# An interaction tower on one core: step 0's factors spread by TensorE, W2 turned earlier, replicas on one queue, gathers moved

## The chip, the cores and the metric

One core of a Trainium2 chip. The time is the device time of the whole program in microseconds. Its engines, as the profile names them: PE is TensorE (PEld its weight loads), DVE is VectorE, ACT is ScalarE, POOL is GpSimd, SP is SyncE, which here only issues transfers. ACT and POOL also issue transfers. An engine that issues a transfer spends its own time on it; this kernel's engines work through their instructions in the order written, and wait at semaphores.

## The reference, cut to what matters

```python
e = stack([tbl_f[ids[:, f]] for f in range(39)], axis=1)       # 512 x 39 x 16, 39 tables of 1000 to 125000 rows
X0 = Xi = e
for W, b in ((W0, b0), (W1, b1), (W2, b2)):                     # W: 128 x (39 * fields of Xi)
    Xi = einsum('hjk,bjd,bkd->bhd', W.reshape(128, 39, -1), X0, Xi) + b[None, :, None]
    res.append(Xi.sum(axis=2))                                  # 512 x 128 each
h = concatenate(res + [dense_ctx], axis=1)                      # 512 x 400
h = maximum(h @ W_top1 + b_top1, 0); h = maximum(h @ W_top2 + b_top2, 0)
y = h @ W_top3                                                  # 512 x 1
```

All is float32. Layer 0 multiplies each pair of the 39 fields, layer 1 each of the 39 fields with each of 128 maps; of layer 2 only the sum over the 16 dimensions is wanted.

## The kernel before, in words

The 512 examples go in 4 chunks of 128 (`CH`); a chunk is 4 steps (`SPC`) of 32 examples, each with N = 512 columns (32 examples x 16 dimensions); a step is 4 tiles (`TPS`) of 128 columns. So there are 16 steps and 64 tiles.

**Embeddings.** POOL fetches one field of one chunk (128 rows of 64 B) per indirect DMA into `emb` (L255), 39 per chunk, two chunks being held. Chunk 0 is fetched ahead of everything; the others are spread behind the sums of given tiles (`GATHERS`, L49). For each step TensorE transposes 16 slices (`turn_emb`, L312), and ACT copies the result to `x0_sb` (`copy_emb`, L560) with 58 rows: the 39 fields and the first 19 again (`wrap`, L553). `EMB_TILE` (L51) says in which tile that happens. Four further transposes (`turn_x0p`, L319) give x0 with the columns on the partitions.

**Layer 0.** The pairs are taken by distance: field j times field j + d. Three distances (`DPT`) stand one above the other on 117 partitions, so 20 distances are seven groups. For each step `load_rep` (L206) makes 8 tiles of replicas with DMAs from SBUF to SBUF, each of 39 rows: number 0 has x0 three times, number 1 + t the rows moved by the three distances of group t. These are 23 DMAs. In steps 0 and 1 the odd numbers go through ACT's queue, the even ones through SP's; from step 2 all go through SP's. VectorE multiplies number 0 with number 1 + t into `z_ring` (L479), TensorE multiplies that with W0 (L329) and adds up the seven in PSUM bank `acc0`. ACT and VectorE make head and tail of x1 from it (L576, L485).

**Layer 1.** For each tile TensorE makes 10 banks (`y_bank`, L345 to L347, three matmuls each); ACT (banks 2, 5, 8) and VectorE (the others) scale each field's part with x0 into `prod`, four banks of PSUM being in use in turn. The first VectorE instruction of a tile is L505. POOL adds up the products (`add_up`, L265 to L272), and TensorE multiplies the sum with blocks of x0 (L354). Tile t + 2 may overwrite the buffer when the sum of tile t is made. The layer-0 products of step s + 1 stand within step s: on VectorE behind banks 15 to 18 and 25 to 27 of the step's 40.

**The start.** W0, W1 and W2 are transposed by TensorE in groups of up to four through the four `y_ps` banks (L302) and copied by ACT (L546). Before tile 0 the order on TensorE is: W0, W1, x0 of step 0, W2, `turn_x0p(0)`, the seven layer-0 products. ACT has between x0's copy and W2's copies its half of the replica DMAs:

```python
                if g == W0_TURNS + W_TURNS:
                    wrap(0)
                    copy_emb(0)
                    act.wait_ge(x0_made, 1)
                    for t in range(1, 1 + NT0, 2):
                        load_rep(act, 0, t)
                copy_turned(g)
```

The same stands in tile 0 for step 1 (L638 to L641).

Of the kernel before, what the change touches and what calls it, by code (L numbers as in the profile page):

```python
# [48 lines left out]
GATHERS = [(0, 0, 128, None), (1, 0, 128, range(0, 12)), (2, 0, 128, range(12, 24)), (3, 0, 128, range(24, 38))]  # L49

EMB_TILE = {1: 0, 2: 2, 3: 6, 4: 12, 5: 14, 6: 17, 7: 21, 8: 25, 9: 29, 10: 33, 11: 37, 12: 42, 13: 45, 14: 49, 15: 53}  # L51
# [47 lines left out]
def build(nc, dense_ctx, ids, tables, w_top1, b_top1, w_top2, b_top2, w_top3, w0, b0, w1, b1, w2, b2,  # L99
          ident_in, mask_in, out):  # L100
    ctx = ExitStack()
    with ctx:
# [33 lines left out]
        idx = sb("idx", [P, len(GATHERS), NF], I32)  # L136
# [4 lines left out]
        prod = sb("prod", [P, 2, PROD, H])  # L141
        x2_p = sb("x2_p", [P, X2_RING, H])
# [63 lines left out]
        def load_rep(eng, s, t):  # L206

            first = DPT * max(t - 1, 0)
            for i in range(min(DPT, ND - first)):
                row = first + i if t > 0 else 0  # L210
                eng.dma_start(rep[i * NF:(i + 1) * NF, s % 2, t], x0_sb[row:row + NF, s % 2]).then_inc(ld_rep[s % 2][t], 16)  # L211
# [4 lines left out]
        def _(sp):  # L216
            def load_idx(g):
                c, r0, r1, _ = GATHERS[g]
                sp.dma_start(idx[0:r1 - r0, g], ids[c * P + r0:c * P + r1]).then_inc(ld_idx0 if g == 0 else ld_idx, 16)

            load_idx(0)
            sp.dma_start(w0_raw, w0).then_inc(ld_w0, 16)
            for g in range(1, len(GATHERS)):
                load_idx(g)
# [9 lines left out]

            for s in range(STEPS):
# [16 lines left out]
        def _(pool):  # L252
            def gather(g, f):
                c, r0, r1, _ = GATHERS[g]
                pool.indirect_dma_start(  # L255
                    out=emb[r0:r1, c % 2, f, :], out_offset=None, in_=tables[f],
                    in_offset=bass.IndirectOffsetOnAxis(ap=idx[0:r1 - r0, g, f:f + 1].bitcast(U32), axis=0)
                ).then_inc((gathered_lo if f < WRAP else gathered_hi)[g], 16)
# [15 lines left out]
            pool.wait_ge(ld_idx0, 16)  # L274
            for g, (_, _, _, tiles) in enumerate(GATHERS):
                if tiles is None:
                    for f in range(NF):
                        gather(g, f)
            pool.wait_ge(ld_idx, 16 * (len(GATHERS) - 1))
            for t in range(TILES):  # L280
                add_up(t)
                for g, first, last in gathers_at(t):
                    c, _, r1, _ = GATHERS[g]
                    if first == 0 and c >= 2:

                        pool.wait_ge(emb_turned, SPC * (c - 2) + r1 // BS)
                    for f in range(first, last):
                        gather(g, f)

        @block.tensor  # L290
        def _(pe):
# [88 lines left out]

            for t in range(TILES):
                s, g = divmod(t, TPS)
                for k in range(BANKS):
# [57 lines left out]
        def _(dve):  # L441
            dve.wait_ge(ld_w0, 16)
# [23 lines left out]
            def l0_products(s, t):  # L466
                n = NT0 * s + t
                if t == 0:
                    dve.wait_ge(ld_rep[s % 2][0], 16 * DPT * (s // 2 + 1))
                dve.wait_ge(ld_rep[s % 2][1 + t], 16 * min(DPT, ND - DPT * t) * (s // 2 + 1))  # L470
# [8 lines left out]
                nc.vector.tensor_tensor(z_ring[0:r, n % Z_RING], rep[0:r, s % 2, 0], rep[0:r, s % 2, 1 + t],  # L479
# [56 lines left out]
        def _(act):  # L536
# [13 lines left out]
            def wrap(g):  # L550
                c, r0, r1, _ = GATHERS[g]
                act.wait_ge(gathered_lo[g], 16 * WRAP)
                nc.scalar.activation(emb[r0:r1, c % 2, NF:ROWS_X0], emb[r0:r1, c % 2, 0:WRAP], ACT.Copy).then_inc(wrapped, 1)  # L553
# [139 lines left out]
```

## Time and profile before

| | |
|---|---|
| time, 3 runs | 771.46 us median (771.38 to 771.52) |
| profiled execution | 770.56 us, its span 768.5 us, mean granted clock 0.953 |
| PE busy | 682.5 us, 89% of the span |
| DVE busy | 559.0 us, 73% |
| POOL busy | 439.3 us, 57% |
| ACT busy | 347.5 us, 45% |
| chain that ended last | PE 73%, DVE 11%, POOL 8%, issue 3%, ACTq 3% |
| DMA | 38.86 MB, mean 51 GB/s |

The span is cut into 40 slices of 19.2 us:

```profile
PE   1324589999769999989999999999999999999998
DVE  2302468899848999887989549898989898989600
ACT  1302154645434646354555326374636363636302
POOL 6750057888837788885777717853535444445500
PEclk9755979999969999999999999999999999999999
```

A digit is the busy share of a slice in tenths, for PEclk the TensorE clock that was granted, 10 tenths being 2.4 GHz and 5 being 1.2. "ACTq" is ACT's queue of transfers, the time in which it issues them. In rows of the trace "[2.70 <-DMA emb...]" is the idle time of the engine before the instruction and what ended it.

### The profile page before, as it was taken

What the parts mean: (1) busy time and instruction counts of PE and PEld (TensorE: products, weight loads), DVE (VectorE), ACT (ScalarE), POOL (GpSimd) and SP (SyncE); (2) the same over time, 40 slices, a digit from 0 to 9 for tenths busy, and PEclk for the clock granted to TensorE, in tenths of its full rate; (3) what the DMA queues carried; (4) which work ended last, traced back from release to release, by engine and by line L of the source; (5) the groups of instructions that cost most, each with busy time, mean ns of one, the idle gap of its engine ahead of it and who ended that gap; (6) DMA issues with size and microseconds to landing.
All of it is one profiled execution on the core that took longest, in us unless ns stands there. A gap on an engine that the chain in (4) does not pass through costs nothing.

```text
span 768.5 us, 10565 instructions
## 1 busy us (share of the span) xinstructions
PE 682.5 (89%) x2889; PEld 499.3 (65%) x2889; DVE 559.0 (73%) x1931; ACT 347.5 (45%) x1047; POOL 439.3 (57%) x416
## 2 busy tenths in 40 slices
PE   1324589999769999989999999999999999999998
PEld 1223367777556767667777777676777776777573
DVE  2302468899848999887989549898989898989600
ACT  1302154645434646354555326374636363636302
POOL 6750057888837788885777717853535444445500
PEclk9755979999969999999999999999999999999999
DMA  8113213030013230303030300301130304000000
GB/s 323 7 14 88 75 23 95 8 96 8 3 52 85 65 98 5 99 4 87 15 82 20 88 11 4 98 1 46 57 91 10 88 14 134 23 1 0 1 1 0
DMA packets 28701, 38.86 MB, mean 51 GB/s; under 512 B 10241, under 2 KB 13505, under 8 KB 28386
## 3 DMA queue, kind: packets, MB, share of 16 engines
q1 hardware_dynamic: 22074, 29.97, 13.7%
q10 hardware_dynamic: 1576, 6.94, 2.6%
q0 software_dynamic: 4992, 1.29, 2.1%
q8 instruction: 23, 0.38, 0.2%
q14 instruction: 36, 0.29, 0.1%
HBM read 8.77 MB, written 0.00 MB: 11 GB/s over the span
## 4 chain that ended last, share of the span: by engine, by line
PE 73%; DVE 11%; POOL 8%; issue 3%; ACTq 3%; DMA 1%; ACT 1%; DVEq 0%; POOLq 0%
PE y_ps L345 16%; PE y_ps L347 15%; PE y_ps L346 15%; PE acc L329 12%; DVE prod L511 8%; POOL emb L255 6%; PE z_ps L361 4%; PE g_ps L354 3%; ACTq L211 3%; PE y_ps L411 2%; PE turn_x L312 2%; DVE x_tail L485 1%; DVE z L489 1%; DMA emb<-in_tbl,idx 1%; POOL prod L265 1%
## 5 line engine op out<-in xcount | busy, mean ns | idle before, releaser
L511 DVE SCALAR_TENSOR_TENSOR prod<-y_ps,x_p,prod 128x128 f32<-128x128 f32 x1600 | 437.3, 342 | 90.3 <-PE y_ps L347 87.8
L610 ACT ACTIVATE prod<-y_ps,x_p 128x128 f32<-128x128 f32 x768 | 219.0, 368 | 287.5 <-PE y_ps L347 287.0
L345 PE MATMUL y_ps<-w_head,x_head 128*128 128x512 f32 (+1 forms) x640 | 310.2, 485 | 15.4 <-ACT prod L610 9.1
L265 POOL TENSOR_TENSOR prod<-prod 128x896 f32<-128x896 f32 x64 | 135.5, 2117 | 229.9 <-DVE prod L511 229.4
L347 PE MATMUL y_ps<-w_head,x_tail 128*128 128x512 f32 (+1 forms) x640 | 252.0, 394 | 0.0
L346 PE MATMUL y_ps<-w_tail,x_head 128*128 128x512 f32 (+1 forms) x640 | 251.4, 393 | 0.0
L255 POOL DMA_INDIRECT emb<-in_tbl,idx x156 | 157.2, 1008 | 43.8 <-issue 33.3
L345 PEld LDWEIGHTS y_ps<-w_head,x_head 128*128 128x128 f32 x640 | 121.9, 191 | 72.8 <-issue 21.1
L346 PEld LDWEIGHTS y_ps<-w_tail,x_head 128*128 128x128 f32 x640 | 122.6, 191 | 45.9 <-issue 23.3
L347 PEld LDWEIGHTS y_ps<-w_head,x_tail 128*128 128x128 f32 x640 | 121.9, 191 | 26.6
L329 PE MATMUL acc<-z_ring,w_tiles 117*128 117x512 f32 (+1 forms) x224 | 113.7, 593 | 0.0
L479 DVE TENSOR_TENSOR z_ring<-rep 117x512 f32<-117x512 f32 (+1 forms) x112 | 76.9, 698 | 41.9 <-DMA rep<-x_sb 37.3
L583 ACT ACTIVATE x_blk<-x_p,mask 128x156 f32<-128x156 f32 x128 | 69.3, 602 | 11.0 <-issue 11.0
L267 POOL TENSOR_TENSOR prod<-prod 128x384 f32<-128x384 f32 x64 | 65.5, 1023 | 5.0
L269 POOL TENSOR_TENSOR prod<-prod 128x256 f32<-128x256 f32 x64 | 49.2, 769 | 5.0
L312 PE MATMUL turn_x<-ident,emb 32*58 32x32 f32 x256 | 16.3, 216 | 39.0 <-DMA emb<-in_tbl,idx 39.0
L329 PEld LDWEIGHTS acc<-z_ring,w_tiles 117*128 117x128 f32 (+1 forms) x224 | 42.1, 190 | 9.6 <-issue 2.9
L354 PE MATMUL g_ps<-x_blk,x_p 128*128 128x320 f32 x128 | 44.8, 432 | 0.0
L312 PEld LDWEIGHTS turn_x<-ident,emb 32*58 32x58 f32 x256 | 14.5, 143 | 46.4 <-DMA emb<-in_tbl,idx 40.1
L595 ACT ACTIVATE g_sum<-g_ps 128x320 f32<-128x320 f32 x64 | 30.7, 479 | 13.9 <-PE g_ps L354 10.9
L361 PE MATMUL z_ps<-g_sum,w_tiles 128*128 128x256 f32 x156 | 35.2, 380 | 0.5 <-ACT g_sum L595 0.5
L560 ACT ACTIVATE x_sb<-turn_x 58x512 f32<-58x512 f32 x16 | 16.8, 1052 | 40.9 <-PE turn_x L312 40.9
(49 smaller groups left out, 287.1 us busy)
## 6 DMA issues: line engine op xcount, KB each, us to landing
rep<-x_sb SPq DMA_DIRECT2D x346, 78.0 KB
g_sum<-in_L_rec_W ACTq DMA_DIRECT2D x2, 2496.0 KB, 15.0
emb<-in_tbl,idx POOLq DMA_INDIRECT x156, 2.4
rep<-x_sb ACTq DMA_DIRECT2D x22, 78.0 KB
rep<-in_W_top SPq DMA_DIRECT2D x1, 768.0 KB, 4.9
z_ring<-in_L_rec_W SPq DMA_DIRECT2D x1, 760.5 KB, 11.6
rep<-in_W_top SPq DMA_DIRECT2D x1, 512.0 KB, 5.5
bias_top<-in_b_top SPq DMA_DIRECT2D x6, 0.5 KB
```

Of the source, the lines that this page charges most:

```text
L255: pool.indirect_dma_start(out=emb[r0:r1, c % 2, f, :], out_offset=None, in_=tables[f], in_offset=bass.IndirectOffsetOnAxis(ap=idx[0:r1 - r ...
L265: nc.gpsimd.tensor_tensor(buf[:, 0:7], buf[:, 0:7], buf[:, 7:14], ALU.add).then_inc(pool_done, 1)
L329: mm = pe.matmul(acc0[:], w0_tiles[0:r, t], z_ring[0:r, n % Z_RING], start=t == 0, stop=t == NT0 - 1)
L345: pe.matmul(dst, head, wh, start=True, stop=False)
L346: pe.matmul(dst, head, wt, start=False, stop=False)
L347: pe.matmul(dst, tail, wh, start=False, stop=True).then_inc(y_ready, 1)
L354: pe.matmul(g_ps[:, 0:NG * GB], x2_p[:, t % X2_RING], x0_blk[:, s % 2, g].rearrange("p j b -> p (j b)"), start=True, stop=True).then_inc(g ...
L361: mm = pe.matmul(z2_ps[:, half * HALF_B:(half + 1) * HALF_B], w2_tiles[:, j], g_sum[:, j, :], start=j == 0, stop=j == NF - 1)
L479: nc.vector.tensor_tensor(z_ring[0:r, n % Z_RING], rep[0:r, s % 2, 0], rep[0:r, s % 2, 1 + t], ALU.mult).then_inc(z_ready, 1)
L511: nc.vector.scalar_tensor_tensor(lane, src, x0_scalar(t, j), lane, ALU.mult, ALU.add).then_inc(dve_done, 1)
L583: ins = nc.scalar.activation(x0_blk[:, s % 2, :, 0:NF, b_], x0_p[:, s % 3], ACT.Copy, scale=mask[:, b_:b_ + 1])
L610: nc.scalar.activation(prod[:, t % 2, i], y_ps[(t * BANKS + k) % SLOTS][:, m * H:(m + 1) * H], ACT.Copy, scale=x0_scalar(t, j)).then_inc(a ...
```

## The change

- The indices come by one DMA for all chunks; POOL waits for it. `GATHERS` now says for each chunk how many fields are fetched ahead of the tiles and in which tiles the rest is: chunk 0 all, chunk 1 22 ahead and 17 in tiles 0 to 7, chunk 2 in tiles 10 to 23 (before 12 to 23), chunk 3 in tiles 24 to 37 (as before).
- `EMB_TILE`: step 4 in tile 10 (before 12), step 5 in 13 (before 14). Step 1's transposes stand between layer 0 of step 0 and tile 0, its ACT copy behind `x1_heads(0)`; `turn_x0p(1)` stays in tile 0.
- W2 is transposed right behind W1, ahead of x0.
- In step 0 the replicas 0 to 5 (`SPREAD` = 5) come from TensorE: a matmul of `x0_sb` with a picking matrix `pick` (columns of the identity, built by VectorE in the memory of `prod`) puts the moved rows on 117 partitions of a PSUM bank. ACT copies the first to `rep`; VectorE reads the others from PSUM. Replicas 6 and 7 come by five DMAs.
- All replica DMAs go through SP's queue.

```diff
-GATHERS = [(0, 0, 128, None), (1, 0, 128, range(0, 12)), (2, 0, 128, range(12, 24)), (3, 0, 128, range(24, 38))]
-
-EMB_TILE = {1: 0, 2: 2, 3: 6, 4: 12, 5: 14, 6: 17, 7: 21, 8: 25, 9: 29, 10: 33, 11: 37, 12: 42, 13: 45, 14: 49, 15: 53}
+GATHERS = [(NF, range(0)), (22, range(0, 8)), (0, range(10, 24)), (0, range(24, 38))]
+
+EMB_TILE = {1: 0, 2: 2, 3: 6, 4: 10, 5: 13, 6: 17, 7: 21, 8: 25, 9: 29, 10: 33, 11: 37, 12: 42, 13: 45, 14: 49, 15: 53}
+
+SPREAD = 5
...
-        idx = sb("idx", [P, len(GATHERS), NF], I32)
+        idx = sb("idx", [P, CH, NF], I32)
+        pick = prod[0:ROWS_X0, 0].rearrange("p a h -> p (a h)")[:, 0:(1 + SPREAD) * DPT * NF].rearrange(
+            "p (b j) -> p b j", j=NF)
...
+        def diagonals(first, step, n):
+
+            cols = ident[0:ROWS_X0, first:first + NF]
+            return bass.AP(tensor=cols.tensor, offset=cols.offset, dep_tracking_offset=cols.dep_tracking_offset,
+                           ap=[cols.ap[0], [step, n], cols.ap[1]])
+
+        def rep_loads(s, t):
+
+            return s // 2 + 1 - (1 if s % 2 == 0 and t <= SPREAD else 0)
...
+            sp.dma_start(idx[:], ids.rearrange("(c p) f -> p c f", p=P)).then_inc(ld_idx, 16)
...
-                for t in range(0, 1 + NT0, 2 if s < 2 else 1):
-                    load_rep(sp, s, t)
+                for t in range(0 if s > 0 else 1 + SPREAD, 1 + NT0):
+                    load_rep(s, t)
...
-            pool.wait_ge(ld_idx0, 16)
-            for g, (_, _, _, tiles) in enumerate(GATHERS):
-                if tiles is None:
-                    for f in range(NF):
-                        gather(g, f)
-            pool.wait_ge(ld_idx, 16 * (len(GATHERS) - 1))
+            pool.wait_ge(ld_idx, 16)
+            for c in range(2):
+                for f in range(GATHERS[c][0]):
+                    gather(c, f)
             for t in range(TILES):
                 add_up(t)
-                for g, first, last in gathers_at(t):
-                    c, _, r1, _ = GATHERS[g]
-                    if first == 0 and c >= 2:
-
-                        pool.wait_ge(emb_turned, SPC * (c - 2) + r1 // BS)
+                for c, first, last in gathers_at(t):
+                    if first == 0:
+
+                        pool.wait_ge(emb_turned, SPC * (c - 1))
                     for f in range(first, last):
-                        gather(g, f)
+                        gather(c, f)
...
-                    turn_emb(0)
                     pe.wait_ge(ld_w2, 16)
                 turn_weights(g)
+            pe.wait_ge(w_copied, len(turns))
+            pe.wait_ge(w_tailed, W_TURNS)
+
+            def spread_rows(t):
+
+                if t > SLOTS - 1:
+                    pe.wait_ge(z_ready, t - SLOTS + 1)
+                dst = y_ps[0 if t == 0 else 1 + (t - 1) % (SLOTS - 1)][0:DPT * NF, :]
+                pe.matmul(dst, pick[:, t * DPT:(t + 1) * DPT, :].rearrange("p b j -> p (b j)"), x0_sb[:, 0],
+                          start=True, stop=True).then_inc(rows_spread, 1)
+
+            turn_emb(0)
+            pe.wait_ge(x0_made, 1)
+            pe.wait_ge(pick_made, 2)
+            for t in range(SLOTS):
+                spread_rows(t)
             turn_x0p(0)
             for t in range(NT0):
                 l0_product(0, t)
-            pe.wait_ge(w_copied, len(turns))
-            pe.wait_ge(w_tailed, W_TURNS)
+                if SLOTS + t <= SPREAD:
+                    spread_rows(SLOTS + t)
+            turn_emb(1)
...
+            dve.wait_ge(ld_ident, 16)
+            nc.vector.tensor_copy(pick[:, 0:DPT], diagonals(0, 0, DPT)).then_inc(pick_made, 1)
+            nc.vector.tensor_copy(pick[:, DPT:], diagonals(0, 1, SPREAD * DPT)).then_inc(pick_made, 1)
...
-                    dve.wait_ge(ld_rep[s % 2][0], 16 * DPT * (s // 2 + 1))
-                dve.wait_ge(ld_rep[s % 2][1 + t], 16 * min(DPT, ND - DPT * t) * (s // 2 + 1))
+                    wait(dve, ld_rep[s % 2][0], 16 * DPT * rep_loads(s, 0))
+                wait(dve, ld_rep[s % 2][1 + t], 16 * min(DPT, ND - DPT * t) * rep_loads(s, 1 + t))
+                factors = rep[:, s % 2, 1 + t]
+                if s == 0 and t < SPREAD:
+                    dve.wait_ge(first_made, 1)
+                    dve.wait_ge(rows_spread, t + 2)
+                    factors = y_ps[1 + t % (SLOTS - 1)]
...
-                nc.vector.tensor_tensor(z_ring[0:r, n % Z_RING], rep[0:r, s % 2, 0], rep[0:r, s % 2, 1 + t],
+                nc.vector.tensor_tensor(z_ring[0:r, n % Z_RING], rep[0:r, s % 2, 0], factors[0:r, :],
...
-                if g == W0_TURNS + W_TURNS:
-                    wrap(0)
-                    copy_emb(0)
-                    act.wait_ge(x0_made, 1)
-                    for t in range(1, 1 + NT0, 2):
-                        load_rep(act, 0, t)
                 copy_turned(g)
+            wrap(0)
+            copy_emb(0)
+            act.wait_ge(rows_spread, 1)
+            nc.scalar.activation(rep[0:DPT * NF, 0, 0], y_ps[0][0:DPT * NF, :], ACT.Copy).then_inc(first_made, 1)
             copy_x0p(0)
             act.wait_ge(ld_const, 16 * 5)
             x1_heads(0)
+            copy_emb(1)
...
-                        if tile == t and k == ACT_BANKS[0]:
+                        if tile == t and k == ACT_BANKS[0] and s_ > 1:
                             copy_emb(s_)
-                            if s_ == 1:
-                                act.wait_ge(x0_made, 2)
-                                for r in range(1, 1 + NT0, 2):
-                                    load_rep(act, 1, r)
                         if tile == t and k == ACT_BANKS[-1]:
                             copy_x0p(s_)
-                        if tile == t + 1 and k == ACT_BANKS[-1] and group_of(s_) > group_of(s_ - 1):
-                            wrap(group_of(s_))
+                        if tile == t + 1 and k == ACT_BANKS[-1] and s_ % SPC == 0:
+                            wrap(s_ // SPC)
```

## Rows read from the trace of the kernel before

**Rows 1.** Instructions in order of time, 0 to 62 us: start, length, engine, line, count, [idle before].
```profile
2.94 1.09 POOL L255 DMA_INDIRECT emb<-in_tbl,idx  x1 [2.49 <-DMA idx<-in_ids]
...
50.54 0.94 POOL L255 DMA_INDIRECT emb<-in_tbl,idx  x1 [0.30 <-issue]
52.97 1.06 PE L312 MATMUL turn_x<-ident,emb 32*58 32x32 f32 x16 [26.16 <-DMA emb<-in_tbl,idx]
...
54.06 1.05 ACT L560 ACTIVATE x_sb<-turn_x 58x512 f32<-58x512 f32 x1 [25.65 <-PE turn_x L312]
```

**Rows 2.** Instructions in order of time, 62 to 82 us, ACT and PE.
```profile
66.77 3.25 ACT L546 ACTIVATE w_tiles<-y_ps 128x512 f32<-128x512 f32 x6 [11.67 <-issue]
67.42 5.17 PE L302 MATMUL y_ps<-ident,g_sum 128*128 128x128 f32 x23 [9.80 <-ACT w_tiles L546]
...
73.10 6.30 PE L329 MATMUL acc<-z_ring,w_tiles 117*128 117x512 f32 x14
...
81.11 0.47 PE L345 MATMUL y_ps<-w_head,x_head 128*128 128x512 f32 x1 [1.72 <-DVE x_tail L485]
```

**Rows 3.** Instructions in order of time, PE, from 98 us.
```profile
98.42 0.69 PE L345 MATMUL y_ps<-w_head,x_head 128*128 128x384 f32 x1 [9.05 <-ACT prod L610]
```

**Rows 4.** Instructions in order of time, DVE: first one of tiles 0, 4, 8, 12, 16, 24, 28.
```profile
82.09 0.35 DVE L505 SCALAR_TENSOR_TENSOR prod<-y_ps,x_p,b_rows 128x128 f32<-128x128 f32 x1 [0.53 <-PE y_ps L347]
...
132.62 0.34 DVE L505 SCALAR_TENSOR_TENSOR prod<-y_ps,x_p,b_rows 128x128 f32<-128x128 f32 x1
...
170.43 0.35 DVE L505 SCALAR_TENSOR_TENSOR prod<-y_ps,x_p,b_rows 128x128 f32<-128x128 f32 x1
...
206.56 0.34 DVE L505 SCALAR_TENSOR_TENSOR prod<-y_ps,x_p,b_rows 128x128 f32<-128x128 f32 x1
...
258.39 0.34 DVE L505 SCALAR_TENSOR_TENSOR prod<-y_ps,x_p,b_rows 128x128 f32<-128x128 f32 x1
...
334.02 0.34 DVE L505 SCALAR_TENSOR_TENSOR prod<-y_ps,x_p,b_rows 128x128 f32<-128x128 f32 x1
...
376.18 0.34 DVE L505 SCALAR_TENSOR_TENSOR prod<-y_ps,x_p,b_rows 128x128 f32<-128x128 f32 x1
```

**Rows 5.** Instructions in order of time, PE and POOL, around 217 and 345 us.
```profile
217.73 1.06 PE L312 MATMUL turn_x<-ident,emb 32*58 32x32 f32 x16 [10.14 <-DMA emb<-in_tbl,idx]
...
342.83 0.94 POOL L255 DMA_INDIRECT emb<-in_tbl,idx  x1 [0.30 <-issue]
...
345.17 1.02 PE L312 MATMUL turn_x<-ident,emb 32*58 32x32 f32 x16 [2.70 <-DMA emb<-in_tbl,idx]
```

**Rows 6.** Stretches: length, PE, PEld, DVE, ACT, POOL busy (count), clock, DMA share, GB/s.
```profile
55.00:67.40 12.40, 2.63 (x13) 2.22 (x11) 2.71 (x4) 0.73 (x3) 0.00 (x0) 0.50 0.54 135
73.00:73.50 0.50, 0.50 (x3) 0.34 (x3) 0.00 (x0) 0.41 (x2) 0.00 (x0) 0.83 0.00 0
103.50:104.00 0.50, 0.50 (x3) 0.40 (x2) 0.00 (x0) 0.37 (x2) 0.50 (x1) 0.61 0.00 0
349.00:350.00 1.00, 1.00 (x4) 0.77 (x4) 0.98 (x4) 0.00 (x0) 0.69 (x2) 0.68 0.35 94
```

**Rows 7.** Index load (chain); lines L246 (dense_ctx) and L539 (W2); PE from 17 us.
```profile
0.75 1.92 DMA idx<-in_ids
...
DMA to landing us min/median/max: 5.3/5.3/5.3
...
DMA to landing us min/median/max: 18.2/18.2/18.2
...
23.29 3.51 PE L302 MATMUL y_ps<-ident,g_sum 128*128 128x128 f32 x23 [1.02 <-DVE w_tail L462]
```

**Rows 8.** Instructions in order of time, POOL and DVE, from 106 us.
```profile
106.78 1.32 POOL L255 DMA_INDIRECT emb<-in_tbl,idx  x1 [0.31 <-issue]
...
106.60 0.68 DVE L479 TENSOR_TENSOR z_ring<-rep 117x512 f32<-117x512 f32 x1
```

**Rows 9.** Line L211, 110 to 135 us: length min/median/max in ns, first and last start.
```profile
L211 SPq DMA_DIRECT2D rep<-x_sb x23: 743/743/752, 116.1 to 133.4; - x23
```

More of the change, by code:

```diff
@@ L76 @@
 PROD = ACT_PER_TILE + LANES
-def group_of(s):
-    c, r = s // SPC, s % SPC * BS
-    return next(g for g, (gc, r0, r1, _) in enumerate(GATHERS) if gc == c and r0 <= r < r1)
 def gathers_at(t):
-    for g, (_, _, _, tiles) in enumerate(GATHERS):
-        if tiles is not None and t in tiles:
-            i = t - tiles.start
-            yield g, NF * i // len(tiles), NF * (i + 1) // len(tiles)
+    for c, (done, tiles) in enumerate(GATHERS):
+        if t in tiles:
+            i, n = t - tiles.start, NF - done
+            yield c, done + n * i // len(tiles), done + n * (i + 1) // len(tiles)
 def wait(eng, sem, value):
@@ L159, in build @@
                                                            sem("ld_top"), sem("ld_dense"))
-        ld_idx0, ld_idx = sem("ld_idx0"), sem("ld_idx")
+        ld_idx = sem("ld_idx")
         ld_ident = sem("ld_ident")
-        gathered_lo = [sem(f"gathered_lo{g}") for g in range(len(GATHERS))]
-        gathered_hi = [sem(f"gathered_hi{g}") for g in range(len(GATHERS))]
-        wrapped = sem("wrapped")
+        gathered_lo = [sem(f"gathered_lo{g}") for g in range(CH)]
+        gathered_hi = [sem(f"gathered_hi{g}") for g in range(CH)]
+        wrapped, rows_spread, first_made = sem("wrapped"), sem("rows_spread"), sem("first_made")
+        pick_made = sem("pick_made")
         ld_rep = [[sem(f"ld_rep{q}_{t}") for t in range(1 + NT0)] for q in range(2)]
@@ L204, in x0_scalar @@
             return x0_p[:, (t // TPS) % 3, t % TPS, j:j + 1]
[L206 to L211, printed above, removed]
+        def diagonals(first, step, n):
[4 more added lines that the diff above has]
+            return s // 2 + 1 - (1 if s % 2 == 0 and t <= SPREAD else 0)
         block = ctx.enter_context(nc.Block())
@@ L233, in _, with load_rep @@
                 sp.dma_start(bias_top[:, t:t + 1], b_.rearrange("(p o) -> p o", o=1)).then_inc(ld_dense, 16)
+            def load_rep(s, t):
+                first = DPT * max(t - 1, 0)
+                for i in range(min(DPT, ND - first)):
+                    row = first + i if t > 0 else 0
+                    sp.dma_start(rep[i * NF:(i + 1) * NF, s % 2, t],
+                                 x0_sb[row:row + NF, s % 2]).then_inc(ld_rep[s % 2][t], 16)
             for s in range(STEPS):
@@ L252, in _, with gather @@
         def _(pool):
-            def gather(g, f):
-                c, r0, r1, _ = GATHERS[g]
+            def gather(c, f):
                 pool.indirect_dma_start(
-                    out=emb[r0:r1, c % 2, f, :], out_offset=None, in_=tables[f],
-                    in_offset=bass.IndirectOffsetOnAxis(ap=idx[0:r1 - r0, g, f:f + 1].bitcast(U32), axis=0)
-                ).then_inc((gathered_lo if f < WRAP else gathered_hi)[g], 16)
+                    out=emb[:, c % 2, f, :], out_offset=None, in_=tables[f],
+                    in_offset=bass.IndirectOffsetOnAxis(ap=idx[:, c, f:f + 1].bitcast(U32), axis=0)
+                ).then_inc((gathered_lo if f < WRAP else gathered_hi)[c], 16)
             def add_up(t):
@@ L306, in turn_emb @@
                 c, r = s // SPC, s % SPC * BS
-                g = group_of(s)
-                pe.wait_ge(gathered_hi[g], 16 * (NF - WRAP))
-                pe.wait_ge(wrapped, g + 1)
+                if s % SPC == 0:
+                    pe.wait_ge(gathered_hi[c], 16 * (NF - WRAP))
+                    pe.wait_ge(wrapped, c + 1)
                 wait(pe, x0p_made, s)
@@ L391, in _ @@
                     for s_, tile in EMB_TILE.items():
-                        if tile == t and k == EMB_AT:
+                        if tile == t and k == EMB_AT and s_ > 1:
                             turn_emb(s_)
@@ L548, in copy_turned, with wrap @@
                                      ACT.Copy).then_inc(w_copied, 1)
[L550 to L553, printed above, removed]
+            def wrap(c):
+                act.wait_ge(gathered_lo[c], 16 * WRAP)
+                nc.scalar.activation(emb[:, c % 2, NF:ROWS_X0], emb[:, c % 2, 0:WRAP], ACT.Copy).then_inc(wrapped, 1)
             def copy_emb(s):
```

7 lines of the change are left out of this document (removed).

## The prediction

> **What bounds the kernel now.** I read the page first: TensorE (PE) is busy 89% of the span and 73% of the chain that ended last is PE, so any gain has to come from stretches where PE stands still or runs slowly. Then I asked for the waits by stretch, for the instructions in order of time around each wait, for the granted clock there, and last for the start of each step. Four places stand out.
>
> One: until 52.97 us nothing but the 39 gathers of chunk 0 on GpSimd (POOL) sets the pace, from 2.94 to 50.54, 47.60 over 38 intervals, so 1.25 us each; the last lands 2.4 us after its start and TensorE transposes it [rows 1]. x0 of step 0 stands in SBUF at 54.06 + 1.05 = 55.11.
>
> Two: from there to the first product of tile 0 at 81.11 pass 26.0 us. ScalarE (ACT) spent 11.67 us of them issuing replica DMAs and reached its next W2 copy only at 66.77; PE waited 9.80 us for that copy, then did the remaining 23 W2 transposes in 5.17 us, four transposes of x0, and the seven layer-0 products in 6.30 us; 1.72 us for the head and tail of x1 close the stage [rows 2].
>
> Three: in tile 0 PE waits 9.05 us, until 98.42, for a ScalarE product [rows 3], since ScalarE again issues 11 replica DMAs, those of step 1. The beginnings of the steps on VectorE show the price: step 0 lasts from 82.09 to 132.62, 50.53 us; step 1 lasts 37.81 and step 2 36.13 [rows 4]. Step 1 holds one set of transposes of an x0 and step 2 none (the table of tiles has none from 8 to 11), so such a set costs 1.68 us wherever it stands.
>
> Four: PE waits 10.14 us at 217.7 for the gathers of chunk 1 and 2.70 us at 345.2 for those of chunk 2 [rows 5]. Step 3, with the first of these waits, lasts 51.83 us and step 6, with the second, 42.16 [rows 4].
>
> The clock belongs to this. PE had 1.2 GHz (0.50) at 55.00 to 67.40 and came back to 2.4 GHz at about 73.2, after work since 67.42; at about 103.9, after work since 98.42; at about 349.3, after work since 345.17 [rows 2, 3, 5, 6]. So the rise came 5.8, 5.4 and 4.2 us after the work began, and before that everything on PE took twice its time.
>
> **The change part by part.** The sum is made against the profiled execution, 770.56 us with a span of 768.5; the median of the runs is 771.46, 0.90 more, and I add that at the end.
>
> *One load of the indices.* Four loads of 128 rows become one of 512 pieces of 156 B, and POOL waits for all of it. The first load took 1.92 us from issue to landing; the nearest row for many small pieces is the load of dense_ctx, also 512 pieces, 5.3 us beside 1.3 MB of weights [rows 7]. So the whole gather chain starts 0 to 3.4 us later. I take +0.5: the dense load shared its queue with three larger ones, while here the index load leads its queue. Everything up to the first tile moves with it. W0, behind it on SP's queue, has all the gathers as cover.
>
> *W2 turned ahead of the fields.* Its 39 transposes and ten ScalarE copies move from behind the replicas to right behind W1's. W2 landed 18.2 us after an issue at 1.67, so at 19.9 [rows 7]. 23 of the transposes took 5.17 us [rows 2]; all ten groups at that pace take under 9 us, from the end of W1's at 26.8 [rows 7] to about 36, and the gathers hide them until 52.97. Without that cover they would cost these 9 us.
>
> *Spreading by TensorE.* Of the 23 replica DMAs of step 0 (12 on SP, 11 on ScalarE's queue) five stay, on SP: the last two groups. The rest become six matmuls of 58 rows onto 117 rows and 512 columns with a picking matrix, one ScalarE copy of the first (all later products read their second factor straight from PSUM). A product of that shape took 6.30 / 7 = 0.90 us at 2.4 GHz [rows 2]. Thirteen such products (six spreads, seven of layer 0) are 11.7 us, with 0.5 for the four transposes of x0 12.2. PE starts them at 55.15 in a lowered clock; I let it rise 5 us in, between the rows, and the slow stretch then costs 2.5 more (2.1 to 2.9 by the rows). PE ends layer 0 at 55.15 + 14.7 = 69.85. VectorE is not later: it may multiply when the second spread is done, its product of 117x512 takes 0.68 us [rows 8], and each PE step between two of them is longer. The ScalarE copy of the first replica costs about 0.7 and lies beside the second spread. The five DMAs, issued one per 0.79 us from 55.13 (22 intervals from 116.1 to 133.4 where SP issues alone) [rows 9], have been issued by 59.1 and are wanted after 65. The transposes of step 1 (1.06 us in [rows 1]) now stand between layer 0 and tile 0, inside the 1.72 us in which PE waits for x1 anyway. First product of tile 0: 69.85 + 1.72 = 71.57, with the index load 72.1. Gain 81.11 - 72.1 = **9.0 us**. The picking matrix costs VectorE two copies right after the identity has landed; the first spread comes 50 us later.
>
> *Step 1's replicas through SP alone.* The 9.05 us wait goes, because ScalarE issues nothing. What is late next? SP issues 23 DMAs in 18.1 us when alone [rows 9]. It starts when ScalarE has copied x0 of step 1, about 1.8 us after the end of layer 0, so at about 72; the first six are issued by 77 and the last by 90. They are wanted from bank 15 (about 12 us into the step, 85) and bank 25 (about 22 us in, 94), landing included: margins of 5 us and of about 2. So step 0 lasts what step 1 lasts now. The transposes of x0 onto rows that remain in tile 0 (0.5) and the two missing products of x2 in tiles 0 and 1 (0.5 each) about cancel. Gain 50.53 - 37.81 = **12.7 us**. This includes 1 to 1.5 us of slow clock after that wait.
>
> *22 gathers of chunk 1 ahead.* POOL goes on after chunk 0: 22 x 1.25 = 27.5 us, from about 52.3 to 79.8. The first sum of products is due when VectorE ends tile 0, at about 80. They fill a hole; if they ran past it, the sum (4.8 us) would still have until tile 2 at about 90, for tile 2 is the first whose buffer it frees. The other 17 go into tiles 0 to 7, at most 3 to a tile where there were 3 or 4, and are done two tiles before the transposes of step 4, which now stand in tile 10. So the 10.14 us wait goes, and the slow clock after it. Steps 2 and 3 together: now 36.13 + 51.83 = 87.96, then each with one set of transposes, 2 x 37.81 = 75.62. Gain **12.3 us**.
>
> *Chunk 2 over 14 tiles.* Its gathers begin in tile 10; tile 23 gets 3 instead of 4. The fourth is the one at 342.83 that PE waited for until 345.17 [rows 5]. Without it the last lands 1.25 us earlier, and 1.45 of the 2.70 remain. Whether the clock still falls is open. Before tile 0 PE stood still for 1.72 us and kept 2.4 GHz, so I say no. Gain 42.16 - 37.81 - 1.45 = **2.9 us**; if the clock falls as now, 1.2.
>
> Sum: 9.0 + 12.7 + 12.3 + 2.9 = 36.9. 770.56 - 36.9 = 733.7, plus 0.90 gives **734.5 us**.
>
> A rule that speaks against the change: a gather took 1.32 us instead of the usual 0.94 when a VectorE product with both factors in SBUF began just before it [rows 8]. By the trace, then, 0.38 us per such meeting, paid by POOL. The Trainium skill says the same of the port pair (SBUF — State Buffer, "Who interferes with whom": a VectorE instruction with two SBUF inputs and a GpSimd one that reads SBUF exclude each other, and whichever is second is blocked). It adds that issue order decides who pays. Here gathers run beside step 0's products for the first time, of which two still read SBUF twice. By the trace POOL pays 0.8 us and the end does not move; by the rule taken the other way VectorE waits up to 0.94 us twice and the time is 1.9 us more.
>
> **The rivals.** *A: POOL overloaded.* If each of the 22 gathers took 1.32 + 0.30 us, as beside VectorE [rows 8], they would end at 88, the first sum at 93, and tile 2 would wait about 3 us, the backlog then worn off in the tiles to 7: 737.5. Against it: nearly all of the 22 run while VectorE is idle or reads PSUM, as beside the 0.94 ones.
>
> *B: step 1's replicas late.* With the transfers slower (beside the gathers, or landing late) by a half, 23 DMAs take 27 us and end at 99, with the landing 101.5, against 94 wanted: 7.5 us of standing PE, a slow clock after it and so about 10 in all: 744.5. Against it: the steady 0.79 while other gathers ran.
>
> *C: spreading does not pay.* The layer-0 stage is held by a chain between PE, ScalarE and VectorE that goes at the pace of the old one (hand-overs through four banks, PSUM factors). Then the 9.0 us are missing: 743.5. Against: every hand-over is under 1 us, and PE has 0.9 us of work for each.
>
> *D, slower than before: the clock stays low.* PE now comes out of 17 us of idleness in small pieces (16 transposes, a pause of 1.1 us, the spreads). Each microsecond in which PE is the bound and has 1.2 GHz costs half a microsecond, so from 74 us of it on (until about tile 7) the whole gain is eaten; at 100 us of it the time is 784.5. For it: the clock was low for all of 55.00 to 67.40 although PE worked 2.63 us of it [rows 6]. Against it: three rises within 6 us of steady work.
>
> **How the numbers follow.** Forecast 0.76, A 0.07, B 0.06, C 0.07, D 0.04. The forecast's own range: index load 0 to 3.4 (from -0.5 to +2.9), clock at the start 0.4 either way, chunk 2 from -1.45 to +1.7, hence 732 to 739.5. For 8 in 10 I take 731 to 741, which adds A. What a measurement of this kernel can tell from no change is 0.2%, 1.5 us: only D reaches there; 0.95 faster, 0.01 same, 0.04 slower.
>
> **What would show it.** In the new trace: no ScalarE queue entries with replicas; layer 0 ending at 69 to 71; tile 0's first product at 71 to 73; step 0 near 38 us; no PE wait in tile 10 or 12; about 1.4 us in tile 25; gathers on POOL without a gap until about 80, the first sum at once behind them. The forecast is wrong if the first gather starts much after 3.5, if a product of layer 0 waits for a replica in step 0, or if PE still shows 0.50 after 61.

## The result

The changed kernel takes 743.34 us (median of 4 runs, 742.75 to 743.49) against 771.42 (770.89 to 771.52): ratio 0.9636, 95% interval 0.9624 to 0.9647. It is faster by 28 us; I had forecast 734.5 (731 to 741). The direction and three of the four terms held, the term of the start did not, and a loss at the end stood in no case of mine.

The page of the profile after: span, busy time, granted clock by slices, chain that ended last.

```profile
span 741.4 us, 10564 instructions
...
PE 689.8 (93%) x2901; PEld 495.6 (67%) x2901; DVE 557.6 (75%) x1933; ACT 348.7 (47%) x1048; POOL 437.3 (59%) x416
...
PEclk9955999999999999999999999999999999999899
...
PE 80%; DVE 11%; POOL 5%; issue 3%; DMA 1%; ACT 0%; DVEq 0%; POOLq 0%; ACTq 0%
```

The replica DMAs are gone from the chain (ACTq 0%), but PE is busy 7.3 us longer than before. Its six new products explain 5.4 of them at 0.9 us each, and the slow stretches after the three old waits, which ought to have made it shorter, are gone. The clock row has a 5 in the fourth slice (55.6 to 74.1 us), where PE works without a pause, and an 8 in the last but two, where the kernel before has a 9. Now the starts of the steps, that is VectorE's first instruction of tiles 0, 4, 8, 16, 24 and 28, to be read beside [rows 4]:

```profile
80.05 0.35 DVE L531 SCALAR_TENSOR_TENSOR prod<-y_ps,x_p,b_rows 128x128 f32<-128x128 f32 x1 [0.46 <-PE y_ps L348]
...
117.63 0.34 DVE L531 SCALAR_TENSOR_TENSOR prod<-y_ps,x_p,b_rows 128x128 f32<-128x128 f32 x1
...
155.46 0.33 DVE L531 SCALAR_TENSOR_TENSOR prod<-y_ps,x_p,b_rows 128x128 f32<-128x128 f32 x1
...
231.08 0.34 DVE L531 SCALAR_TENSOR_TENSOR prod<-y_ps,x_p,b_rows 128x128 f32<-128x128 f32 x1
...
306.68 0.34 DVE L531 SCALAR_TENSOR_TENSOR prod<-y_ps,x_p,b_rows 128x128 f32<-128x128 f32 x1
...
345.87 0.35 DVE L531 SCALAR_TENSOR_TENSOR prod<-y_ps,x_p,b_rows 128x128 f32<-128x128 f32 x1
```

| term | before | after | gain | forecast |
|---|---|---|---|---|
| start of tile 0 on VectorE | 82.09 | 80.05 | 2.0 | 9.0 |
| step 0 | 50.53 | 37.58 | 13.0 | 12.7 |
| steps 2 and 3 | 87.96 | 75.62 | 12.3 | 12.3 |
| step 6 | 42.16 | 39.19 | 3.0 | 2.9 |
| from step 15's start to the end | 74.64 | 77.91 | -3.3 | 0 |

With 0.1 from the other steps the sum is 27.1, the difference of the spans. PE in order of time at the start of the changed kernel:

```profile
53.80 1.03 PE L313 MATMUL turn_x<-ident,emb 32*58 32x32 f32 x16 [22.33 <-DMA emb<-in_tbl,idx]
55.93 7.17 PE L383 MATMUL y_ps<-x_sb,prod 58*117 58x512 f32 x8 [1.11 <-ACT x_sb L585]
62.90 0.59 PE L320 MATMUL turn_x<-ident,x_sb 39*128 39x39 f32 x4
63.42 2.07 PE L330 MATMUL acc<-z_ring,w_tiles 117*128 117x512 f32 x2
65.43 2.05 PE L383 MATMUL y_ps<-x_sb,prod 58*117 58x512 f32 x2
...
71.40 6.03 PE L330 MATMUL acc<-z_ring,w_tiles 117*128 117x512 f32 x10
77.35 1.01 PE L313 MATMUL turn_x<-ident,emb 32*58 32x32 f32 x16
79.05 0.50 PE L346 MATMUL y_ps<-w_head,x_head 128*128 128x512 f32 x1 [0.69 <-DVE x_tail L511]
```

```profile
60.00:66.00 6.00, 6.00 (x11) 2.27 (x10) 2.06 (x3) 0.30 (x1) 4.61 (x5) 0.50 0.16 30
66.00:72.00 6.00, 6.00 (x7) 1.46 (x6) 1.11 (x2) 0.00 (x0) 4.65 (x5) 0.50 0.08 7
...
74.00:75.00 1.00, 1.00 (x3) 0.52 (x2) 0.00 (x0) 0.00 (x0) 0.93 (x1) 0.81 0.11 8
698.00:702.00 4.00, 4.00 (x6) 1.23 (x6) 0.00 (x0) 0.00 (x0) 0.00 (x1) 0.63 0.00 0
702.00:706.00 4.00, 4.00 (x6) 1.18 (x4) 0.00 (x0) 0.00 (x0) 0.00 (x0) 0.52 0.00 0
```

PE is busy 6.00 of 6.00 us and has 1.2 GHz; it gets 2.4 GHz only at about 74.4, 18.5 us after the spreads began and 3 us after the last of them. At the end it falls, again fully busy, from about 699 to 706. What the two places share is products with few contraction rows: the spreads use 58, four products of the dense context 16, these between others on 117 and 128 rows.

### The profile page after: what moved, and what is told of

It reads as the page before. It is cut to its first block, busy times and chain, and to the rows that moved or that the text cites. A ratio compares the mean times of both kernels' runs of the same rounds, so it can differ in the third digit from the quotient of the medians.

```text
span 741.4 us, 10564 instructions
## 1 busy us (share of the span) xinstructions
PE 689.8 (93%) x2901; PEld 495.6 (67%) x2901; DVE 557.6 (75%) x1933; ACT 348.7 (47%) x1048; POOL 437.3 (59%) x416
## 4 chain that ended last, share of the span: by engine, by line
PE 80%; DVE 11%; POOL 5%; issue 3%; DMA 1%; ACT 0%; DVEq 0%; POOLq 0%; ACTq 0%
PE y_ps L346 18%; PE y_ps L348 16%; PE y_ps L347 16%; PE acc L330 14%; DVE prod L537 8%; POOL emb L259 5%; PE z_ps L362 5%; PE g_ps L355 4%; PE y_ps L428 2%; PE turn_x L313 2%; DVE x_tail L511 2%; PE y_ps L383 2%; DVE z L515 1%; PE turn_x L320 1%; DMA emb<-in_tbl,idx 1%
## 5 line engine op out<-in xcount | busy, mean ns | idle before, releaser
L348 PE MATMUL y_ps<-w_head,x_tail 128*128 128x512 f32 (+1 forms) x640 | 249.4, 390 | 0.0
L347 PE MATMUL y_ps<-w_tail,x_head 128*128 128x512 f32 (+1 forms) x640 | 248.7, 389 | 0.0
L346 PEld LDWEIGHTS y_ps<-w_head,x_head 128*128 128x128 f32 x640 | 120.2, 188 | 61.4 <-issue 19.3
L347 PEld LDWEIGHTS y_ps<-w_tail,x_head 128*128 128x128 f32 x640 | 120.7, 189 | 45.5 <-issue 23.3
L348 PEld LDWEIGHTS y_ps<-w_head,x_tail 128*128 128x128 f32 x640 | 120.3, 188 | 26.3
L330 PE MATMUL acc<-z_ring,w_tiles 117*128 117x512 f32 (+1 forms) x224 | 117.5, 609 | 0.0
L505 DVE TENSOR_TENSOR z_ring<-rep 117x512 f32<-117x512 f32 (+1 forms) x107 | 71.8, 683 | 0.0
L273 POOL TENSOR_TENSOR prod<-prod 128x256 f32<-128x256 f32 x64 | 47.5, 742 | 5.0
L276 POOL TENSOR_TENSOR x_p<-prod 128x128 f32<-128x128 f32 x64 | 32.8, 512 | 5.0
```

What stands on the lines that cost most here:

```text
L330: mm = pe.matmul(acc0[:], w0_tiles[0:r, t], z_ring[0:r, n % Z_RING], start=t == 0, stop=t == NT0 - 1)
L346: pe.matmul(dst, head, wh, start=True, stop=False)
L347: pe.matmul(dst, head, wt, start=False, stop=False)
L348: pe.matmul(dst, tail, wh, start=False, stop=True).then_inc(y_ready, 1)
```

## Experiments

All kernels are compared with runs of the kernel before on the same chip (medians 770.9 to 771.5). The experiments ran on three chips, so a difference between two of them can hold 0.7 us of that. My first theory (ROWS): products on few rows hold or pull TensorE's clock down, however busy it is. Its rivals: CHAIN (my rival C: the hand-overs between the engines set the pace), and ONE-HOT (it is the mostly zero weights).

**Rows alone.** The same spreads, contracted over 128 rows, those added being zero.

```diff
-        x0_sb = sb("x0_sb", [ROWS_X0, 2, N])
+        x0_sb = sb("x0_sb", [P, 2, N])
...
-        pick = prod[0:ROWS_X0, 0].rearrange(...)
+        pick = prod[:, 0].rearrange(...)
...
-            cols = ident[0:ROWS_X0, first:first + NF]
+            cols = ident[:, first:first + NF]
...
+            nc.vector.memset(x0_sb[:, 0], 0.0).then_inc(x0_zeroed, 1)
```

> The six spreads contract over 128 rows instead of 58, the added rows of x0 and of the picking matrix being zero; same result, same nominal duration. Theory ROWS (the clock was held down because the spreads use 58 of 128 rows): the clock rises while they run, 4 to 6 us after 55.9, tile 0 begins 5 to 7 us earlier, time 736 to 738. Theory ONE-HOT (products with mostly zero weights, or any product at this place, leave the clock low) and theory CHAIN: 743.3 within 1, clock 0.50 until about 74 as now.

Measured: 732.09 us (five runs, 731.89 to 735.77; the profiled one is the slowest), 11.2 less than the changed kernel. Stretches of its trace:

```profile
60.50:61.00 0.50, 0.50 (x2) 0.02 (x2) 0.00 (x0) 0.00 (x0) 0.20 (x2) 0.58 0.50 137
61.00:62.00 1.00, 1.00 (x4) 0.23 (x3) 0.69 (x1) 0.00 (x0) 0.93 (x1) 1.00 0.14 16
```

PE in order of time:

```profile
55.78 6.23 PE L384 MATMUL y_ps<-x_sb,prod 128*117 128x512 f32 x8 [1.17 <-ACT x_sb L587]
...
71.93 0.51 PE L347 MATMUL y_ps<-w_head,x_head 128*128 128x512 f32 x1 [0.68 <-DVE x_tail L513]
```

The clock rises at 60.9, 5.1 us after the spreads begin, and tile 0 starts at 71.93 instead of 79.05. The weights are as sparse as before, so ONE-HOT falls, and so does CHAIN: every hand-over is still there. 7.1 of the 11.2 us are the start. The rest is clock lost less elsewhere, but where is not in the records of the four faster runs, only their mean clock: 0.984 against 0.977 in the profiled one, which fell at the end (54.07 us from tile 63 on) and in step 6 (40.69). A mean of 0.984 is also that of a later version (chunk 2 in tiles 8 to 21, without the 24 products) whose profile has no fall after the start, so the four faster runs probably had none at the end either, although its 16-row products were still there.

**The clock full beforehand.** 24 products on 128 rows during the gathers.

```diff
+            for _ in range(24):
+                pe.matmul(z2_ps[:], w2_tiles[:, 0], w2_tiles[:, 0:4].rearrange("p t h -> p (t h)"), start=True, stop=True)
             turn_emb(0)
             pe.wait_ge(x0_made, 1)
```

> Theory CLOCK (the 6.7 us missing at the start are TensorE at 1.2 GHz through spreads and layer 0, 55.9 to 74.7, whereas every hand-over is short): 24 more products on 128 rows (into a bank that is not yet in use) fill TensorE's wait for the gathers, so x0 arrives at a granted 2.4 GHz; if it holds through the spreads, tile 0 begins at about 71 instead of 79.05 and the time falls by about 8, to 735. If the spreads themselves pull the clock down it falls by less, 3 to 6. Theory CHAIN (hand-overs between TensorE, ScalarE and VectorE hold the stage): 743.3 within 1.

Measured: 740.70 us (737.18 to 742.13). Stretches:

```profile
50.00:54.00 4.00, 4.00 (x16) 1.70 (x15) 0.00 (x0) 0.00 (x0) 3.09 (x4) 1.00 0.08 8
...
57.50:58.00 0.50, 0.50 (x3) 0.18 (x1) 0.00 (x0) 0.01 (x1) 0.50 (x1) 1.00 0.30 74
58.00:58.50 0.50, 0.50 (x2) 0.18 (x1) 0.25 (x1) 0.00 (x0) 0.20 (x2) 0.80 0.51 143
58.50:59.00 0.50, 0.50 (x2) 0.32 (x1) 0.50 (x2) 0.00 (x0) 0.50 (x1) 0.50 0.22 33
...
71.50:72.00 0.50, 0.50 (x2) 0.31 (x1) 0.00 (x0) 0.00 (x0) 0.50 (x1) 0.55 0.20 17
```

TensorE came to the 58-row spreads at 2.4 GHz and lost it at 58.3, 2.5 us into them, without any idle time from their start on; it got it back only at 72.0. That the spreads themselves lower it is not shown by this: ahead of them PE had stood still for 1.11 us behind 16 transposes on 32 rows, and falls after such a pause come without any 58-row product as well. In the kernel before, the clock fell at 346.2, 1.0 us after the wait of 2.70 us had ended, and with spreads on 128 rows it fell too (below, at 55.4). What sets the 58-row spreads apart is how long it then stays low: 13.7 us here, 3.4 us in those two. The 8 us that I expected at best became 2.6, a little under the 3 to 6 that I had given for the case of a fall.

**No spreading.** The change with the old replica DMAs of step 0 on two queues.

```diff
-            for t in range(SLOTS):
-                spread_rows(t)
...
-                if SLOTS + t <= SPREAD:
-                    spread_rows(SLOTS + t)
...
+            act.wait_ge(x0_made, 1)
+            for t in range(1, 1 + NT0, 2):
+                ...  # the DMAs of load_rep, on ScalarE's queue
```

> Spreading undone, everything else of the change kept: the 23 replica DMAs of step 0 through SP's (12) and ScalarE's (11) queue as before the change. From the trace of before the last replica product then ends about 16 us after x0 is in SBUF, 55.9 + 15.5 = 71.4, and TensorE, with 117-row products only, ends layer 0 at about 73 to 75. Theory CLOCK/ROWS: tile 0 begins at 75 to 77, so spreading LOSES 2 to 4 us as it stands: 739 to 741. My prediction's view (spreading saves the DMA time): slower than 743.3 by 2 or more.

Measured: 738.09 us (736.18 to 738.84), 5.3 us faster than the changed kernel. PE:

```profile
63.17 10.06 PE L330 MATMUL acc<-z_ring,w_tiles 117*128 117x512 f32 x14 [6.78 <-DVE z_ring L501]
...
74.87 0.50 PE L346 MATMUL y_ps<-w_head,x_head 128*128 128x512 f32 x1 [0.69 <-DVE x_tail L507]
```

PE stands still for 6.78 us and is still done earlier, because its products on 117 rows get the clock at about 69, 5.9 us after they begin. So in the start, where the edit acts, spreading on 58 rows costs 4.2 us (tile 0 at 79.05 instead of 74.87) and spreading on 128 rows brings 2.9 (71.93). The medians say 5.3 and 6.0 (743.3 and 732.1 against 738.1); the rest lies outside the start. Between the two profiles the end alone makes 3.2 us, for here the clock did not fall there. I had expected 739 to 741 by ROWS, and 2 us or more above 743.3 by the prediction's view.

**Gathers alone, and step 1's DMAs back on ScalarE.** The first puts the new gather plan into the kernel before:

```diff
-GATHERS = [(0, 0, 128, None), (1, 0, 128, range(0, 12)), (2, 0, 128, range(12, 24)), ...]
+GATHERS = [(0, 0, 128, None), (1, 0, 128, range(0, 8)), (2, 0, 128, range(10, 24)), ...]
+AHEAD = [39, 22, 0, 0]
...
+            for f in range(AHEAD[1]):
+                gather(1, f)
```

> The kernel before with the new gather plan alone (22 of chunk 1 ahead, chunk 2 from tile 10, x0 of steps 4 and 5 turned in tiles 10 and 13). The two waits for chunks 1 and 2: 12.3 + 2.9 = 15.2 us less, 756.2. Rival: POOL's longer head delays the first sums and gives 2 to 3 back, 759. If the end of the kernel loses its clock as in the changed kernel, 3.3 more.

Measured: 758.62 us (757.64 to 759.19), between the 756.2 expected and the 759.5 that goes with a fall at the end. In the profile steps 2 and 3 last 75.62 us as forecast, without a wait; step 6 lasts 40.79, for the wait is 1.42 us as forecast but the clock falls after it; and the end is 3.1 us longer (55.83 from tile 63 on, 52.74 before). 768.5 - 757.4 = 11.1 is 0.7 (start) - 0.2 (step 0) + 12.3 + 1.4 - 3.1. The rival on POOL's sums falls: start and step 0 together are 0.5 us shorter.

The second, in the changed kernel:

```diff
+                        if tile == t and k == ACT_BANKS[0] and s_ == 1:
+                            act.wait_ge(x0_made, 2)
+                            for r in range(1, 1 + NT0, 2):
+                                ...  # the 11 odd replica DMAs on ScalarE's queue, SP keeps the even ones
```

> The changed kernel with the replicas of step 1 half on ScalarE's queue again, in tile 0. By the prediction's term step 0 lasts 50.5 instead of 37.6 us: +12.9, 756.2. Rival: the 9 us wait was due to something else of the old start (x0 of step 1 turned inside tile 0): +0 to 3.

Measured: 755.43 us (751.22 to 757.02), 12.1 more than the changed kernel. In the profile step 0 lasts 48.8 us instead of 37.6, and PE's waits show the old one again:

```profile
PE y_ps L346 <- ACT prod L635: 8.9, 1, 8.9
```

**The end on 128 rows.**

```diff
+                                nc.vector.memset(rep[:, 0, 3], 0.0).then_inc(padded, 1)
+                                nc.vector.memset(rep[:, 0, 7], 0.0).then_inc(padded, 1)
...
-                rhs = (z0[:], z1[:], z2, dense_t)[t]
-                w = wt1[0:16, 3, m * P:(m + 1) * P] if t == 3 else wt1[:, t, m * P:(m + 1) * P]
+                rhs = (z0[:], z1[:], z2, rep[:, 0, 7, :])[t]
+                w = wt1[:, t, m * P:(m + 1) * P]
```

> The changed kernel with the four products of the dense context at the end of the program (16 rows each, between products on 128 rows) brought to 128 rows by zeros, the spreads left on 58. Theory ROWS also explains the end: in the changed kernel TensorE, busy without a gap, fell to 0.50 from about 699 to 705 among these products, 3.3 us. Expected: clock 1.00 to the end, last part (first product of tile 63 on VectorE to end of span) 52.7 instead of 56.0, time 740.0 (+0.5 for two memsets at most). Rival: the fall belongs to something else at the end (float32 products in general), time 743.3 as before this edit.

Measured: 741.10 us (738.65 to 741.39); the profiled run has 738.65. In it no product of the end falls, and from tile 63 on it takes 51.4 us (736.9 - 685.47), against 56.0 in the changed kernel and 52.7 in the one before. The other three runs took 2.2 to 2.7 us more (mean clock 0.970 against 0.975), I can't say where. The median moved by 2.2 us where the expectation had 3.3. PE in order of time there:

```profile
694.77 1.02 PE L430 MATMUL y_ps<-z,rep 128*128 128x512 f32 x2
695.63 1.02 PE L430 MATMUL y_ps<-rep 128*128 128x512 f32 x2
```

One profile without a fall proves little, for some kernels with 16 rows show none either. Over all the profiles of this study: with the end on 16 rows the clock fell there in five of nine, with the end on 128 rows in none of four. That is in favour of ROWS, but it does not exclude chance.

**The moment.** 1.8 us of POOL work ahead of the first gather.

```diff
             pool.wait_ge(ld_idx, 16)
+            nc.gpsimd.memset(x2_p[:], 0.0).then_inc(held, 1)
+            for i in range(1):
+                pool.wait_ge(held, i + 1)
+                nc.gpsimd.tensor_tensor(x2_p[:], x2_p[:], x2_p[:], ALU.add).then_inc(held, 1)
```

> The changed kernel with about 1.8 us of POOL work on an unused buffer ahead of the first gather; nothing else. What is told apart: whether the lower clock at the end (699 to 705) belongs to the kernel or to when its 16-row products happen to come. Of seven kernels with the same end four showed the fall in the profile, three did not. If it belongs to the moment: the spans after tile 63 are 52.7 or 56.0 anew, so the time is 743.3 + 1.8 = 745.1, or 741.8 without the fall. If it belonged to the kernel: 745.1 and the fall at the same products.

Measured: 744.23 us (741.71 to 745.22). The profiled run, 741.71, starts tile 0 1.6 us later (81.62) and shows no fall at the end: 739.9 - 687.13 = 52.8 us. The others, at a mean clock of 0.968 instead of 0.972, took 2 to 3.5 us more. So the fall at the end is not in every execution of a kernel with these products. That the moment decides at which they come is the likeliest reading and not shown: only one execution has a profile, and whether the others fell there isn't recorded. PE in order of time at these products, first the kernel before, at 2.4 GHz:

```profile
727.26 1.12 PE L411 MATMUL y_ps<-z,rep 128*128 128x512 f32 x2
728.31 1.12 PE L411 MATMUL y_ps<-rep 16*128 16x512 f32 x2
729.37 1.13 PE L411 MATMUL y_ps<-z,rep 128*128 128x512 f32 x2
```

The changed kernel, falling to 1.2 GHz at about 699:

```profile
697.94 1.12 PE L428 MATMUL y_ps<-rep 16*128 16x512 f32 x2
698.99 2.08 PE L428 MATMUL y_ps<-z,rep 128*128 128x512 f32 x2
701.00 2.07 PE L428 MATMUL y_ps<-rep 16*128 16x512 f32 x2
```

**Better versions.** First the two edits of the start together:

> Both edits of the start: 24 products on 128 rows during the gathers, and spreads on 128 rows. Theory ROWS: the clock is 1.00 when x0 arrives and nothing pulls it down: the 5 us at 1.2 GHz that the spreads still paid (55.8 to 61) go, tile 0 begins 2.3 to 2.7 us earlier than with 128-row spreads alone (VectorE 72.94, so 70.4), time 729.6. Rival: the chain of hand-overs is then the bound, less than 1 us.

Measured: 732.42 us (732.16 to 736.75), no better than 128-row spreads alone: the forecast of 2.5 us missed. In its profile tile 0 starts at 70.89, 1.0 us earlier than there. Stretches:

```profile
54.00:55.00 1.00, 0.60 (x12) 0.49 (x10) 0.00 (x0) 0.30 (x1) 0.70 (x2) 1.00 0.14 8
55.00:55.50 0.50, 0.00 (x0) 0.00 (x0) 0.00 (x0) 0.50 (x1) 0.50 (x1) 0.92 0.25 14
55.50:56.00 0.50, 0.23 (x1) 0.23 (x2) 0.00 (x0) 0.22 (x1) 0.32 (x1) 0.50 0.02 2
```

Here the clock fell at 55.4, in the 1.17 us in which PE waits for ScalarE's copy of x0, behind 16 transposes on 32 rows and an earlier wait of 0.71 us, and came back at 58.8. With the 58-row spreads behind the same pause it had fallen 2.9 us later. Then with the end on 128 rows and chunk 2 in tiles 8 to 21 (`(0, range(8, 22))` for `(0, range(10, 24))`), with and without the 24 products:

> As the run before, plus the end on 128 rows, plus chunk 2's gathers in tiles 8 to 21 instead of 10 to 23. Expected: step 6 back to 37.8 (from 39.2, or 40.7 where the clock falls in the 1.45 us wait), the end without a fall: 729.6 - 1.5 - (0 to 3.3) = 726 to 728. Rival for the gathers: POOL is then short in tiles 8 to 21 and steps 2 to 5 get longer than 37.8.

> Best version without the 24 products in the gather wait: spreads on 128 rows, end on 128 rows, chunk 2's gathers in tiles 8 to 21. The warming bought 1.0 us in the one profile and nothing in the medians (732.4 against 732.1). Expected 729.5 to 730.5; if warming does pay by 1, 730.5.

Measured: 729.42 (729.29 to 729.78), above the 726 to 728 expected, which had been built on the 729.6 that the version before missed, and 730.09 us (729.55 to 730.37), as expected. Step 6 lasts 37.82 us in both, steps 2 to 5 as before, so the wait for chunk 2 is gone and POOL is not short. Last, one more 128-row product in the pause:

```diff
             turn_emb(0)
+            for _ in range(1):
+                pe.matmul(z2_ps[:], w2_tiles[:, 0], w2_tiles[:, 0:4].rearrange("p t h -> p (t h)"), start=True, stop=True)
             pe.wait_ge(x0_made, 1)
```

> As the version with everything, plus one more 128-row product right behind the transposes of x0, in the 1.1 us in which TensorE waits for ScalarE's copy. With 24 products ahead the clock was 1.00 until 55.0 and fell to 0.50 at about 55.4, in that pause, for about 3.5 us. If work in the pause holds the clock, tile 0 begins 1.7 us earlier (VectorE 70.3 instead of 72.0) and the time is 727.7. If it falls all the same: 729.4.

Measured: 728.26 us (727.72 to 729.27), ratio 0.9452 (0.9436 to 0.9468). The stretch at x0's arrival:

```profile
54.00:56.00 2.00, 1.88 (x16) 1.01 (x15) 0.00 (x0) 1.02 (x1) 1.58 (x2) 1.00 0.08 8
```

In order of time, PE's first spreads and VectorE's start of tile 0:

```profile
55.82 3.69 PE L386 MATMUL y_ps<-x_sb,prod 128*117 128x512 f32 x8
...
70.45 0.35 DVE L539 SCALAR_TENSOR_TENSOR prod<-y_ps,x_p,b_rows 128x128 f32<-128x128 f32 x1 [0.47 <-PE y_ps L351]
```

The clock stays at 2.4 GHz from there to the end in this execution (mean 1.00; 0.995 to 1.00 over the four), four spreads take 3.6 us instead of 7.0, and tile 0 starts 1.57 us earlier than with the pause empty. This is the fastest kernel of the study by median, 15 us below the changed one; against the version without the pause filled its interval overlaps (0.9437 to 0.9474), so that last 1.2 us rest on the traces more than on the times.

## Why the prediction was wrong, by its own steps

*Index load*: taken as +0.5. The first gather starts at 3.46 instead of 2.94 [rows 1], right; x0's transposes stand at 53.80, 0.8 later than before and 0.3 later than forecast.

*W2 ahead*: right. PE is done with it at 31.5, 22.3 us before the gathers.

*Spreading*: this step failed, at "I let it rise 5 us in, between the rows", and in its bound of 2.1 to 2.9 us. The prediction had named the sign itself: PE still at 0.50 after 61. The clock rose 18.5 us in. At half speed for 18.5 instead of 5 us the stage is 6.8 us longer, which is the 6.95 between 79.05 and the 72.1 forecast. The rises of [rows 6] came after work that was mostly on 128 or 117 rows, and the spreads use 58; I took every busy microsecond for equal. One of the three rises was misread besides. At 345.17 PE began at 2.4 GHz, fell at 346.2 and was back at 349.6 (0.68 over the microsecond from 349 means two thirds of it at 1.2 GHz), which is 4.5 us after the work began and not 4.2; that alone would have moved the bound by 0.1 us. The sum itself was sound: with 128-row spreads tile 0 starts at 71.93. Rival D named the mechanism, a clock that stays low, but looked for its cause in the pieces and the pause, and priced it only where it would eat the whole gain. The Trainium skill (TensorE: Matmul & The Clock Gate, "What's actually happening") lets the clock follow how busy PE has been recently. The trace differs: from 60 to 72 us PE was busy for 12.00 of 12.00 us, at a granted 0.50. The measurement decides.

*The transposes of step 1 in the wait for x1*: right, the wait for VectorE is then 0.69 us.

*Step 1's replicas through SP*: right, 37.58 us for step 0; putting them back makes step 0 11.2 us longer. Rival B falls.

*22 gathers ahead*: right to 0.1 us. The last starts at 78.98; rival A, which had them end at 88, falls. POOL then waits 7.85 us for the first sum, which the prediction had at once behind them: tile 0 came 7 us late. The rule that speaks against the change cost nothing: one gather, at 72.37, took 1.31 us beside VectorE's products with both factors in SBUF, and these did not wait.

*Chunk 2*: right. The wait left is 1.30 us, and the clock held in the changed kernel. After nearly the same wait (1.34 and 1.42 us) it fell in two of the experiments' profiles (step 6 at 40.7 and 40.8), so "no" was a matter of the moment, worth 1.5 us.

*The end*: a term that the sum held at nothing without a reason given. I took what the change does not touch as unmoved; it got 3.3 us longer, by a fall of the clock among the 16-row products. With the 7.0 us of the start that makes 10.3, and the other terms gave 0.5 more than forecast, so the sum is short by 9.8 us (36.9 against 27.1). Why the clock fell in this execution and not in the kernel before stays open.

## What to carry to other kernels

A product that uses few of TensorE's rows can cost twice: it runs no faster than a full one (1.75 us for 58 rows at 1.2 GHz, 0.90 for 128 at 2.4), and the clock can stay low behind it although TensorE never pauses. Where zeros can fill the rows for nothing, fill them, and ask of each new kind of product what the granted clock did beside that kind, not beside others. And before an edit is priced as a saving of DMAs, ask at which clock the stage behind it will run: here the DMAs with their 6.8 us of standing still had tile 0 started 4 us earlier than spreads at 1.2 GHz.

## What the runs showed of the hardware that I had not expected

- A busy TensorE without idle time at 1.2 GHz for 18.5 us (58-row spreads, then 117-row products among them). With zeros on the other 70 rows the clock rose within 5.1 us, and with work before and in the pause it never fell in the profiled execution.
- A pause of 1.1 to 2.7 us beside 16 transposes on 32 rows can be enough to lose 2.4 GHz (falls at 346.2 in the kernel before and at 55.4 with the 24 products and 128-row spreads, for 3.4 us each). The same kind of pause passed without a fall in step 6 of the changed kernel.
- Alternating 16-row and 128-row products start 1.05 us apart even at 2.4 GHz (the rows of the kernel before at 727 to 730), whereas with 128 rows for all they start 0.86 apart; that alone is 1.3 us of the end (52.7 to 51.4).
- A part that no edit touches can get slower by 3 us, as the end of the changed kernel did, and executions of one kernel differ by as much; where a median of four moved by that little, I relied on the profile of the part that the edit touches.
